# Attention on two images: seam work reordered, and products of the identity while TensorE waits

## The chip, the cores and the metric

The kernel runs on one core of a Trainium2 chip. The metric is the device time of one execution in microseconds, the median of several runs. Five engines run their own instruction streams and meet only at semaphores: TensorE (PE; PEld is its weight load), VectorE (DVE), ScalarE (ACT), GpSimd (POOL) and SyncE (SP), which here issues every DMA.

## The reference

Per image of shape (512, 4096): group norm over 32 groups, then a cross-attention with 1x1 convolutions as projections, then a residual. Cut to what matters:

```
def proj(x, w, g, b): return relu(einsum('oc,bcn->bon', w, x) * g + b)
xf = group_norm(x).reshape(2, 512, 4096)
g_vec = mean(softmax(xf, axis=2) * xf, axis=2)            # one number per channel
kv_in = concat([broadcast(g_vec), xf], axis=1)
q = proj(proj(xf, q_w1, ...), q_w2, ...)                  # 256 channels
k = proj(proj(kv_in, k_w1, ...), k_w2, ...)
v = proj(kv_in, v_w, ...)
attn = softmax(einsum('bcn,bcm->bnm', q, k) / 16, axis=-1)
ctx = einsum('bnm,bcm->bcn', attn, v)
out = x + proj(ctx, o_w, ...)                             # back to 512 channels
```

## The kernel before

It is written without a scheduler: each engine has its own program (`block.tensor`, `block.vector`, ...), and the order in it is the order of the code. Every dependence is a semaphore that one engine raises and another waits for. Nearly every matrix product is made of three: an operand is split into a high part (`_hi`, a rounded copy) and a low part (`_lo`, the rest), and hi x hi, lo x hi and hi x lo are summed in PSUM (`linear`, `three`, all at line 849). ScalarE and GpSimd make most high parts, VectorE most low parts.

An image goes through these stages, with b = 0, 1 the image and blocks of 512 pixels (8 of them, called n):

1. Statistics. For image 0 all eight blocks come in first (1 MB each, `x_img`), VectorE takes their statistics (line 1423), TensorE averages them over a group's channels (`group_means`, `group_variances`, lines 998 and 1003), VectorE and ScalarE make `neg_mean` and `rstd`, by which the weights are scaled into `wq_hi`, `wq_lo`. For image 1 the statistics are gathered during image 0's attention.
2. The query stage. For each block `x_hi` (one of four chunks of 128 channels by ScalarE, three by GpSimd at line 308), `x_lo` (VectorE, line 1073), the first projection `q1` (24 products), ReLU (`finish_q1`), `h_hi`, `h_lo`, the second projection `q2` (12 products), and the store of the result in DRAM. Beside it ScalarE takes exponentials of the image and VectorE sums them (`global_sum`, line 1157) for `g_vec`, and in image 0 takes block maxima (line 1328). Two buffers of `x_hi`, `x_lo` alternate; the odd ones are called `x_hi_odd`, `x_lo_odd`. A ninth block, 0 again, prepares the next stage. In the last four blocks the weights of keys and values are split (`input_weights_low`), then `keys_weights_low`.
3. Keys and values. `k1` of block 0, `q2` of block 7, then the global products (lines 1026 and 1029: `g_vec` times weights, in PSUM banks 7 and 6), from which VectorE makes the biases, then per block four value tiles (`values`, 12 products each) and `k2`. Finishing `k1` needs the bias.
4. Attention, 32 tiles of 128 queries. A tile's scores come in eight pieces through four PSUM banks, VectorE copies them to `probs` with the maximum (line 1192), ScalarE takes exponentials (line 682), VectorE transposes blocks (1205, 1211), SyncE moves each of four chunks by four DMAs to `pt_raw` (454), ScalarE casts it to `pt_hi` (`pt_high`, 690), GpSimd makes `pt_lo` (315), and TensorE multiplies both with the values (918, 922). While tile t is multiplied, tile t + 1 is scored and turned. A copy of scores reuses a chunk of `probs` only once that chunk's DMAs have landed.
5. Output, every four tiles: context divided, transposed on TensorE (932), split, projected (`project_out`, four times 6 products), ReLU by ScalarE (711), residual by GpSimd (`add_residual`, line 270), store. The residual of the third and fourth output reuses the buffers of the first two, so its load of `x` is issued after their stores.

Between the images the last tile's steps of image 0 stand mixed with the first steps of image 1 (`last_step` on each engine). ScalarE, VectorE and GpSimd keep strictly to their order, so an instruction that waits holds all behind it.

## Time and profile before

| | us |
|---|---|
| median of 3 runs (1965.58 to 1970.52) | 1966.88 |
| the profiled execution, its own time | 1970.8 |
| its span, first to last instruction | 1968.9 |
| TensorE busy in the span | 1894.3 (96%) |
| VectorE / ScalarE / GpSimd busy | 1180.2 / 896.6 / 915.1 |
| TensorE waiting for the first statistics | 29.2 |

The profile is of one execution, on the clock of its span. A share of busy time is an average over stages with different limits, so it is read stage by stage; in a row of the timeline the bracket behind an instruction gives how long its engine stood idle before it and what ended the wait. The granted clock is 1.00 at TensorE's upper level of 2.4 GHz and 0.50 at its lower level of 1.2 GHz. Attention takes some 686 us of image 0 and about as much of image 1, the query stages about 80 and 70 us, keys and values about 125 each.

### The profile page before, as it was taken

What the parts mean: (1) busy time and instruction counts of PE and PEld (TensorE: products, weight loads), DVE (VectorE), ACT (ScalarE), POOL (GpSimd) and SP (SyncE); (2) the same over time, 40 slices, a digit from 0 to 9 for tenths busy, and PEclk for the clock granted to TensorE, in tenths of its full rate; (3) what the DMA queues carried; (4) which work ended last, traced back from release to release, by engine and by line L of the source; (5) the groups of instructions that cost most, each with busy time, mean ns of one, the idle gap of its engine ahead of it and who ended that gap; (6) DMA issues with size and microseconds to landing.
All of it is one profiled execution on the core that took longest, in us unless ns stands there. A gap on an engine that the chain in (4) does not pass through costs nothing.

```text
span 1968.9 us, 31014 instructions
## 1 busy us (share of the span) xinstructions
PE 1894.3 (96%) x9656; PEld 1607.6 (82%) x9656; DVE 1180.2 (60%) x2269; ACT 896.6 (46%) x1334; POOL 915.1 (46%) x528
## 2 busy tenths in 40 slices
PE   2989999999999999999979999999999999999998
PEld 1778888888888888888867888888888888888886
DVE  7976675565656565565669667555455555555552
ACT  1754344444344444444458444444434444444443
POOL 1535434444443444444465562454545344444344
PEclk9999999999999999999999999999999999999999
DMA  6122155555454545555762222554444444444443
GB/s 243 43 86 73 50 123 129 132 122 140 105 144 101 144 112 140 121 139 127 215 210 69 92 80 46 118 131 108 126 112 117 107 123 101 123 115 119 119 120 104
DMA packets 223147, 232.75 MB, mean 118 GB/s; under 512 B 21504, under 2 KB 189696, under 8 KB 223104
## 3 DMA queue, kind: packets, MB, share of 16 engines
q1 hardware_dynamic: 223104, 232.23, 44.8%
q8 instruction: 21, 0.34, 0.1%
q14 instruction: 22, 0.18, 0.0%
HBM read 72.76 MB, written 25.17 MB: 50 GB/s over the span
## 4 chain that ended last, share of the span: by engine, by line
PE 85%; DVE 7%; issue 3%; SPq 2%; DMA 2%; POOL 1%; ACT 1%; POOLq 0%; DVEq 0%; ACTq 0%
PE ps L849 51%; PE ps L918 22%; PE ps L922 11%; DVE e_img L1157 1%; SPq L454 1%; DVE x_lo L1073 1%; DVE x_lo_odd L1073 1%; DVE h_lo L1095 1%; DMA x_img<-in_x_dram 1%; PE ps L932 1%; DVE max_part L1328 1%; SPq L396 0%; POOL pt_lo L315 0%; DMA w_raw<-in_w_proj_dram 0%; DMA pt_raw<-probs 0%
## 5 line engine op out<-in xcount | busy, mean ns | idle before, releaser
L315 POOL TENSOR_TENSOR pt_lo<-pt_raw,pt_hi 128x1024 fp32r<-128x1024 f32 x256 | 619.6, 2436 | 781.4 <-ACT pt_hi L690 781.2
L1192 DVE TENSOR_SCALAR_CACHE_REDUCE probs<-ps 128x512 f32<-128x512 f32 x512 | 350.9, 690 | 510.9 <-PE ps L849 502.6
L918 PE MATMUL ps<-v_hl,pt_hi 128*128 128x512 f32 x2048 | 517.9, 395 | 2.0 <-ACT pt_hi L690 2.0
L918 PEld LDWEIGHTS ps<-v_hl,pt_hi 128*128 128x128 f32 x2048 | 368.6, 189 | 69.4 <-ACT pt_hi L690 2.4
L690 ACT CAST pt_hi<-pt_raw 128x1024 fp32r<-128x1024 f32 x256 | 267.3, 1044 | 326.9 <-DMA pt_raw<-probs 311.3
L849 PE MATMUL ps<-k_hi,q_hi 128*128 128x512 f32 x1024 | 399.5, 390 | 0.5 <-DVE probs L1192 0.5
L849 PE MATMUL ps<-k_lo,q_hi 128*128 128x512 f32 x1024 | 398.9, 390 | 0.0
L849 PE MATMUL ps<-k_hi,q_lo 128*128 128x512 f32 x1024 | 398.6, 389 | 0.0
L1205 DVE STREAM_TRANSPOSE probs<-probs 128x1024 f32<-128x1024 f32 x248 | 308.9, 1246 | 112.6 <-ACT probs L682 99.3
L682 ACT ACTIVATE probs<-probs,neg_max 128x1024 f32<-128x1024 f32 x256 | 292.3, 1144 | 41.7 <-DVE neg_max L1217 41.7
L922 PEld LDWEIGHTS ps<-v_hl,pt_lo 128*128 128x128 f32 x2048 | 279.0, 190 | 21.9 <-POOL pt_lo L315 2.1
L922 PE MATMUL ps<-v_hl,pt_lo 128*128 128x256 f32 x2048 | 285.9, 282 | 0.7 <-POOL pt_lo L315 0.7
L704 ACT CAST ct_hi<-ps 128x256 fp32r<-128x256 f32 x64 | 23.8, 372 | 443.5 <-PE ps L932 443.5
L849 PEld LDWEIGHTS ps<-k_hi,q_hi 128*128 128x128 f32 x1024 | 192.4, 188 | 40.6 <-DVE probs L1192 2.1
L849 PEld LDWEIGHTS ps<-k_hi,q_lo 128*128 128x128 f32 x1024 | 192.3, 188 | 40.4
L849 PEld LDWEIGHTS ps<-k_lo,q_hi 128*128 128x128 f32 x1024 | 192.4, 188 | 38.1
L299 POOL TENSOR_SCALAR x_blk<-x_blk,neg_mean,unit 128x256 f32<-128x256 f32 x112 | 78.5, 714 | 100.1 <-DMA x_blk<-in_x_dram 100.1
L270 POOL TENSOR_TENSOR y_out<-y_out,x_res 128x512 f32<-128x512 f32 x60 | 79.6, 1337 | 40.9 <-ACT y_out L711 40.7
L1243 DVE TENSOR_TENSOR q_lo<-q_raw,q_hi 128x256 fp32r<-128x256 f32 x64 | 71.7, 1123 | 7.1 <-ACT q_hi L676 7.1
L849 PE MATMUL ps<-w_hi,x_hi 128*128 128x256 f32 x256 | 72.7, 284 | 0.0
L849 PE MATMUL ps<-w_lo,x_hi 128*128 128x256 f32 x256 | 72.4, 283 | 0.0
L849 PE MATMUL ps<-w_hi,x_lo 128*128 128x256 f32 x256 | 72.4, 283 | 0.0
(145 smaller groups left out, 2176.3 us busy)
## 6 DMA issues: line engine op xcount, KB each, us to landing
pt_raw<-probs SPq DMA_DIRECT2D x1000, 128.0 KB, 2.7
x_res<-in_x_dram SPq DMA_DIRECT2D x96, 256.0 KB, 3.3
x_img<-in_x_dram SPq DMA_DIRECT2D x16, 1024.0 KB, 12.1
out_dram<-y_out SPq DMA_DIRECT2D x60, 256.0 KB, 2.7
x_blk<-in_x_dram SPq DMA_DIRECT2D x28, 512.0 KB, 3.8
q_scratch<-lin SPq DMA_DIRECT2D x32, 256.0 KB, 2.1
q_raw<-q_scratch SPq DMA_DIRECT2D x64, 128.0 KB, 2.5
pt_raw<-turned_first SPq DMA_DIRECT2D x24, 128.0 KB, 2.7
```

The costliest lines, as they stand in the source:

```text
L270: nc.gpsimd.tensor_tensor(row, row, x_res[:, co % 2], ALU.add)\
L299: last = nc.gpsimd.tensor_scalar(x_blk[:, c, cols], x_blk[:, c, cols], neg_mean[:, c:c + 1], unit[:], ALU.add, ALU.mult)
L315: nc.gpsimd.tensor_tensor(pt_lo[:, at].rearrange("p m (a j) -> p m a j", a=NQ), pt_raw[:, c].rearrange("p a m j -> p m a j"), pt_hi[:, at] ...
L682: nc.scalar.activation(probs[:, c + 1], probs[:, c + 1], ACT.Exp, bias=neg_max[:, parity:parity + 1], accum_out=row_sums[:, parity, c:c + ...
L690: nc.scalar.copy(pt_hi[:, place(c, last)].rearrange("p m (a j) -> p m a j", a=NQ), pt_raw[:, c].rearrange("p a m j -> p m a j")).then_inc( ...
L849: last = nc.tensor.matmul(out_ap, w, m, start=(k == 0), stop=(k == n - 1))
L918: nc.tensor.matmul(bank, pt_hi[:, at, k], v_hl[:, m], start=(m == 0), stop=False)
L922: last = nc.tensor.matmul(bank[:, 0:TC], pt_lo[:, at, k], v_hl[:, m, 0:TC], start=False, stop=(m == NT - 1))
L1073: last = nc.vector.scalar_tensor_tensor(out=lo[:, c], in0=x_img[:, c, key_cols(block)], scalar=neg_mean[:, c:c + 1], in1=hi[:, c].bitcast( ...
L1192: nc.vector.tensor_scalar(score_cols(j), ps[:, S_BANK + j % RING_S], SCALE, None, ALU.mult, ALU.max, accum_out=blk_max[:, j:j + 1]).then_i ...
L1205: nc.vector.transpose(probs[:, c].rearrange("p (r m j) -> p r m j", r=NQ, m=KT), probs[:, c + 1].rearrange("p (m r j) -> p r m j", r=NQ, m ...
L1243: nc.vector.tensor_tensor(q_lo[:, slot], q_raw[:, slot], q_hi[:, slot].bitcast(F32), ALU.subtract)\
```

## The change

It moves work at five places and adds some:

- Start: blocks 0 and 7 of image 0 come in as four DMAs of one chunk each, and the constants ahead of block 7; VectorE takes each chunk's statistics as it lands. `vaff`, used later, has a semaphore of its own.
- While it waits for statistics TensorE multiplies the identity with itself into a PSUM bank that nobody reads (16, 3 and 16 times, `keep_busy`), at the start only.
- The first `q1` of an image is two functions: `q1_first` takes the products that need no `x_lo`, chunk by chunk as weights are split, `q1_first_low` the other eight. VectorE makes the weights' low parts ahead of `x_lo`. Between the images `ctx_row` comes ahead of `x_lo` too, and ScalarE does `finish_q1` of the first block ahead of the four outputs.
- `k1` of block 0 waits for each chunk of weights by itself; `keys_weights_low` and `pair_exponents` stand later; the first value tile comes ahead of the global products, which move to banks 3 and 2 and so wait for `q2_out`.
- In the first attention tile of an image ScalarE casts the fourth chunk ahead of the next tile's exponentials. At the very end VectorE adds the residuals instead of GpSimd, and the last two loads go to a part of `probs` of their own (`x_end`), issued when the last transpose is done.

The diff, cut to its core:

```diff
@@ SyncE
+            def load_quarters(n):
+                for c in range(NC):
+                    sp.dma_start(x_img[:, c, key_cols(n)], x[0, c, :, key_cols(n)]).then_inc(quarter_in(n, c), 16)
...
+                else:
+                    sp.wait_ge(turned, START + (b + 1) * (NT * NCH))
+                    load_end(b, blk, 2)
+                    load_end(b, blk, 3)
...
-            for n in range(NBLK):
+            load_quarters(0)
+            for n in range(1, NBLK - 1):
                 load_block(0, n)
             sp.dma_start(aff[:], affine).then_inc(const_in, 16)
-            sp.dma_start(vaff[:], v_affine).then_inc(const_in, 16)
             sp.dma_start(ident[:], ident_in).then_inc(const_in, 16)
             sp.dma_start(group_mean[:], group_in).then_inc(const_in, 16)
+            load_quarters(NBLK - 1)
             load_weights(slice(0, NWQ), wq_in)
+            sp.dma_start(vaff[:], v_affine).then_inc(vaff_in, 16)
@@ ScalarE, step
+                if first:
+                    pt_high(t, 3)
                 exponential(t + 1, (i + 1) % 2, 0)
                 exponential(t + 1, (i + 1) % 2, 1)
-                pt_high(t, 3)
+                if not first:
+                    pt_high(t, 3)
@@ ScalarE, last_step
-                    q2_weights_high(b + 1)
+                    act.wait_ge(wq_in, b * 16 + 32)
+                    act.wait_ge(pv_done, START + (b + 1) * (NT * NCH) - (NCH - SPLIT_CHUNKS))
                     q1_weights_high(b + 1)
                 ctx_part_out(t, 1)
+                if more_images:
+                    q2_weights_high(b + 1)
                 ct_high(t, g * NC, TPB - 1)
...
                     x_high_block(b + 1, 1, 1, x_hi_odd)
+                    finish_q1(b + 1, 0)
@@ ScalarE, image
                 global_exp(b, NPAIR - 1, 2)
+                global_exp(b, NPAIR - 1, 3)
                 finish_q2(b, NBLK - 2)
-                global_exp(b, NPAIR - 1, 3)
@@ TensorE
+            def q1_first(b):
...
+                        if oc == 0:
+                            pe.wait_ge(wq_split, b * NC + c + 1)
+                        nc.tensor.matmul(ps[:, oc], wq_hi[:, WQ1 + c, cols], x_hi[:, c], start=(c == 0), stop=False)
+                        nc.tensor.matmul(ps[:, oc], wq_lo[:, WQ1 + c, cols], x_hi[:, c], start=False, stop=False)
...
+            def q1_first_low(b):
+                pe.wait_ge(xl_ready, START + q_half(b, 0, 1) + 1)
...
                 if more_images:
-                    pe.wait_ge(wq_split, (b + 2) * NC)
-                    q1(b + 1, 0, x_hi, x_lo, range(0, 1))
+                    q1_first(b + 1)
                 turn_context(t, g * NC, TPB - 1)
                 if more_images:
-                    q1(b + 1, 0, x_hi, x_lo, range(1, NO))
+                    q1_first_low(b + 1)
...
-                pe.wait_ge(wkv_split, (b + 1) * (NC + 1))
-                k1(b, 0, True)
+                k1_first(b)
                 q2(b, NBLK - 1)
+                values(b * NBLK, 0)

                 pe.wait_ge(g_ready, b + 1)
+                pe.wait_ge(q2_out, START + results(b, NBLK, 0))
...
+            def keep_busy(times):
+
+                for _ in range(times):
+                    nc.tensor.matmul(ps[:, V_BANK, 0:P], ident[:], ident[:], start=True, stop=True)
+
+            pe.wait_ge(const_in, 48)
+            keep_busy(16)
             group_means(0)
+            keep_busy(3)
             group_variances(0)
-            pe.wait_ge(wq_split, NC)
-            q1(0, 0, x_hi, x_lo)
+            keep_busy(16)
+            q1_first(0)
+            q1_first_low(0)
@@ VectorE
+                finish_context(t, 1)
+                if more_images:
                     x_low_block(b + 1, 0, 0, x_hi, x_lo)
-                finish_context(t, 1)
                 ct_low(t, TPB - 1)
...
+                else:
+                    for co in range(NC):
+                        add_residual((b + 1) * NBLK - 1, co)
...
+                    if n == NBLK - 1:
+                        input_weights_low(b, NC - 1)
                     global_sum(b, pair, c)
                     global_sum(b, pair, c + 1)
-                    if n >= NBLK - NC:
+                    if NBLK - NC <= n < NBLK - 1:
                         input_weights_low(b, n - NBLK + NC)
-                    if n == NBLK - 1:
-                        keys_weights_low(b)
-                        pair_exponents(b)
                 q1_low(b, NBLK - 1)
+                pair_exponents(b)
...
                 last.then_inc(g_ready, 1)
+                keys_weights_low(b)
...
             coefficients(0)
+            q_weights_low(0)
             x_low_block(0, 0, 0, x_hi, x_lo)
-            q_weights_low(0)
```

In the built programs the order at three of these places is as follows; names in brackets are the semaphores that an instruction waits for. TensorE between the images, before; `wq` are the query weights, `x_hi` and `x_lo` the next image's first block, `ctx_row` the last context:

```order
L849 MATMUL ps<-x_hi,wq_hi 128x512 [waits q1_out,xl_ready,wq_split]
L849 MATMUL ps<-x_hi,wq_lo 128x512
L849 MATMUL ps<-x_lo,wq_hi 128x512
...
L932 MATMUL ps<-ident,ctx_row 128x128 [waits ct_split,ctx_ready]
...
L849 MATMUL ps<-x_hi,wq_hi 128x512 [waits q1_out,xl_ready]
...
L849 MATMUL ps<-ct_hi,wo_hi 128x512 [waits o_relu,ct_split]
```

and now:

```order
L912 MATMUL ps<-x_hi,wq_hi 128x512 [waits wq_split,xh_ready,q1_out]
L913 MATMUL ps<-x_hi,wq_lo 128x512
L912 MATMUL ps<-x_hi,wq_hi 128x512 [waits wq_split,xh_half]
...
L999 MATMUL ps<-ident,ctx_row 128x128 [waits ct_split,ctx_ready]
...
L920 MATMUL ps<-x_lo,wq_hi 128x512 [waits xl_ready]
L920 MATMUL ps<-x_lo,wq_hi 128x512 x7
L883 MATMUL ps<-ct_hi,wo_hi 128x512 [waits o_relu,ct_split]
```

The wait for `x_lo` (`xl_ready`) moved from ahead of all 24 products to behind 16 of them and behind the context's transposes. VectorE at the same place, before:

```order
L1088 SCALAR_TENSOR_TENSOR wq_lo<-w_raw,rstd,wq_hi 128x256 [waits wq_hi_done] x3
L1073 SCALAR_TENSOR_TENSOR x_lo<-x_img,neg_mean,x_hi 128x512 [waits xh_ready,xl_ready]
L1073 SCALAR_TENSOR_TENSOR x_lo<-x_img,neg_mean,x_hi 128x512 [waits xh_half] x3
L1231 SCALAR_TENSOR_TENSOR ctx_row<-ps,row_inv,ctx_part 128x256 [waits ct_ready,part_ready]
L1237 TENSOR_TENSOR ct_lo<-ps,ct_hi 128x2x128 [waits ct_hi_done]
```

and now:

```order
L1168 SCALAR_TENSOR_TENSOR wq_lo<-w_raw,rstd,wq_hi 128x256 [waits wq_hi_done] x3
L1311 SCALAR_TENSOR_TENSOR ctx_row<-ps,row_inv,ctx_part 128x256 [waits ct_ready,part_ready]
L1153 SCALAR_TENSOR_TENSOR x_lo<-x_img,neg_mean,x_hi 128x512 [waits xh_ready,xl_ready]
L1153 SCALAR_TENSOR_TENSOR x_lo<-x_img,neg_mean,x_hi 128x512 [waits xh_half] x3
L1317 TENSOR_TENSOR ct_lo<-ps,ct_hi 128x2x128 [waits ct_hi_done]
```

`ctx_row` moved ahead of the four parts of `x_lo`. ScalarE in the first attention tile, before; `pt_in3` is the landing of the fourth chunk's DMAs, `probs` the next tile's exponentials:

```order
L690 CAST pt_hi<-pt_raw 128x1024 [waits pv_done,pt_in2]
L682 ACTIVATE probs,row_sums<-probs,neg_max 128x1024 [waits inv_ready,max_ready]
L682 ACTIVATE probs,row_sums<-probs,neg_max 128x1024
L690 CAST pt_hi<-pt_raw 128x1024 [waits pv_done,pt_in3]
L682 ACTIVATE probs,row_sums<-probs,neg_max 128x1024 x2
L690 CAST pt_hi<-pt_raw 128x1024 [waits pv_done,pt_in1]
```

and now:

```order
L715 CAST pt_hi<-pt_raw 128x1024 [waits pv_done,pt_in2]
L715 CAST pt_hi<-pt_raw 128x1024 [waits pv_done,pt_in3]
L707 ACTIVATE probs,row_sums<-probs,neg_max 128x1024 [waits inv_ready,max_ready]
L707 ACTIVATE probs,row_sums<-probs,neg_max 128x1024 x3
L715 CAST pt_hi<-pt_raw 128x1024 [waits pv_done,pt_in1]
```

The cast of the fourth chunk moved from between the exponentials to ahead of them, and all four exponentials now stand behind its wait for a DMA.

## Rows read from the trace of the kernel before

**Rows 1.** Windows view, by stage: busy us PE, PEld, DVE, ACT, POOL; clock; DMA.

```profile
54.00:117.00 63.00, 54.95 (x229) 41.62 (x227) 62.78 (x88) 50.33 (x85) 28.41 (x19) 1.00 0.14 50
274.00:960.00 686.00, 686.00 (x3479) 583.63 (x3478) 403.28 (x817) 303.12 (x465) 317.39 (x145) 1.00 0.51 128
1022.00:1080.00 58.00, 53.86 (x235) 43.65 (x234) 56.74 (x88) 50.72 (x85) 40.65 (x21) 1.00 0.23 84
```

**Rows 2.** Timeline of the start: start, length, engine, line, operation, [idle before <- what ended it].

```profile
25.35 2.47 DVE L1423 BATCH_NORM_STATS2 bn_part<-x_img 128x6 f32<-128x512 f32 x4 [0.24 <-DMA x_img<-in_x_dram]
26.59 0.20 ACT L830 ACTIVATE small<-ident 128x1 f32<-128x1 f32 x1 [24.57 <-DMA group_mean<-in_group_dram]
29.22 0.56 PE L998 MATMUL ps<-small,group_mean 128*128 128x4 f32 x2 [29.22 <-DVE small L1302]
33.63 4.59 DVE L1073 SCALAR_TENSOR_TENSOR x_lo<-x_img,neg_mean,x_hi 128x512 fp32r<-128x512 f32 x4
50.49 1.65 DVE L1095 TENSOR_TENSOR h_lo<-lin,h_hi 128x512 fp32r<-128x512 f32 x2 [3.25 <-ACT h_hi L595]
```

**Rows 3.** Timeline between the images, four engines, by engine.

```profile
1000.96 0.77 PE L849 MATMUL ps<-x_hi,wq_hi 128*128 128x512 f32 x1 [6.90 <-issue]
...
996.77 4.08 DVE L1073 SCALAR_TENSOR_TENSOR x_lo<-x_img,neg_mean,x_hi 128x512 fp32r<-128x512 f32 x4
...
1017.66 1.38 DVE L1095 TENSOR_TENSOR h_lo<-lin,h_hi 128x512 fp32r<-128x512 f32 x2 [7.33 <-ACT h_hi L595]
...
1010.32 0.78 ACT L711 ACTIVATE y_out<-ps,aff 128x512 f32<-128x512 f32 x1 [3.12 <-PE ps L849]
...
1018.43 1.77 POOL L270 TENSOR_TENSOR y_last<-y_last,x_res 128x512 f32<-128x512 f32 x1 [0.53 <-DMA x_res<-in_x_dram]
1020.18 3.74 POOL L308 TENSOR_SCALAR x_hi<-x_img,neg_mean,unit 128x512 fp32r<-128x512 f32 x3
```

**Rows 4.** Windows view of three short stretches, for TensorE's pace and clock.

```profile
39.86:45.57 5.71, 5.71 (x13) 4.51 (x14) 5.71 (x6) 0.12 (x1) 0.00 (x0) 1.00 0.00 0
45.57:48.36 2.79, 2.79 (x12) 2.26 (x11) 1.61 (x3) 0.66 (x1) 0.00 (x0) 1.00 0.00 0
117.70:121.10 3.40, 3.40 (x9) 2.62 (x9) 3.37 (x8) 1.28 (x3) 0.00 (x0) 0.51 0.83 242
```

**Rows 5.** Timeline of TensorE from queries to keys and values, both images.

```profile
116.94 0.50 PE L849 MATMUL ps<-x_hi,w_hi 128*128 128x512 f32 x1 [3.28 <-DVE w_lo L1171]
...
126.83 1.84 PE L1026 MATMUL ps<-g_vec,wg_raw 128*128 128x1 f32 x16
128.53 1.97 PE L1029 MATMUL ps<-wg_raw,g_wide 128*128 128x256 f32 x8
...
136.16 0.49 PE L849 MATMUL ps<-h_hi,w_hi 128*128 128x512 f32 x1
...
1078.12 0.50 PE L849 MATMUL ps<-x_hi,w_hi 128*128 128x512 f32 x1 [2.18 <-DVE w_lo L1171]
```

**Rows 6.** VectorE's sums at line 1157, 50 to 70 us: ns min/median/max.

```profile
L1157 DVE SCALAR_TENSOR_TENSOR e_img<-e_img,x_img x4: 1211/1220/3415, 56.9 to 69.7; 128x1024 f32<-128x1024 f32 x4
```

**Rows 7.** Timeline of image 1's first attention tile, SyncE, ScalarE, VectorE, TensorE.

```profile
1216.41 5.12 SPq L454 DMA_DIRECT2D pt_raw<-turned_first  x8
...
1223.86 1.05 ACT L690 CAST pt_hi<-pt_raw 128x1024 fp32r<-128x1024 f32 x1 [1.25 <-DMA pt_raw<-turned_first]
1226.53 1.16 ACT L682 ACTIVATE probs<-probs,neg_max 128x1024 f32<-128x1024 f32 x1 [1.61 <-DVE neg_max L1217]
...
1238.29 0.69 DVE L1192 TENSOR_SCALAR_CACHE_REDUCE probs<-ps 128x512 f32<-128x512 f32 x1 [4.44 <-DMA pt_raw<-probs]
...
1229.89 2.11 PE L918 MATMUL ps<-v_hl,pt_hi 128*128 128x512 f32 x8 [1.00 <-ACT pt_hi L690]
```

**Rows 8.** Timeline of the end, ScalarE and GpSimd.

```profile
1961.54 0.78 ACT L711 ACTIVATE y_last<-ps,aff 128x512 f32<-128x512 f32 x1 [0.58 <-PE ps L849]
...
1963.71 2.60 POOL L270 TENSOR_TENSOR y_last<-y_last,x_res 128x512 f32<-128x512 f32 x2 [2.75 <-DMA x_res<-in_x_dram]
```

More of the change, by code:

```diff
@@ L474, in store_out @@
                     .then_inc(y_stored[co], 16)
-                if co + 2 < NC:
+                if co + 2 < NC and not end:
                     load_res(b, blk, co + 2)
@@ L837, in _ @@
             x_high_block(0, 1, 1, x_hi_odd)
+            finish_q1(0, 0)
             with act.Fori(0, BATCH - 1) as b:
@@ L1025, in image @@
                     for c in range(NC):
[L1026 removed]
+                        nc.tensor.matmul(ps[:, 3, 8 + oc:9 + oc], wg_raw[:, c, oc * P:(oc + 1) * P], g_vec[:, c:c + 1],
                                          start=(c == 0), stop=(c == NC - 1))
                 for c in range(NC):
[L1029 removed]
+                    last = nc.tensor.matmul(ps[:, 2, 0:TC], g_wide[:, c], wg_raw[:, NC + c], start=(c == 0),
                                             stop=(c == NC - 1))
                 last.then_inc(glob_ready, 1)
[L1033 removed]
+                for u in range(1, TPB):
+                    values(b * NBLK, u)
+                pe.wait_ge(glob_done, b + 1)
+                values_k2(b, 0, TPB)
+                k1(b, 1)
+                with pe.Fori(1, NBLK - 1) as blk:
                     values_k2(b, blk)
[L1035 removed]
+                    k1(b, blk + 1)
                 values_k2(b, NBLK - 1)
```

96 lines of the change are left out of this document (68 added, 28 removed).

## The prediction

> **What bounds the kernel now.** I read the busy shares by stage first, then the stretches in which TensorE stands still, then what the other engines do there. In both attention stages TensorE is the bound: it is busy in all 686.00 us of the longest stretch [rows 1], so nothing in the change can shorten those. In the stage that projects queries it is not: there VectorE is busy 62.78 of 63.00 us in image 0 and 56.74 of 58.00 us in image 1, TensorE only 54.95 and 53.86 [rows 1]. So a TensorE wait inside the query stage costs nothing by itself; what counts there is when VectorE's chain starts and where it stands still. VectorE stands still 3.25 us at the start, for the first `h_hi` [rows 2], and 7.33 us between the images [rows 3]. The seams are the places to look at: the start, the passage from queries to keys and values, the first attention tile, the passage between the images, the end.
>
> **The start.** TensorE gets the group means at 29.22, VectorE begins the low parts at 33.63 and TensorE the first projection at 39.86 [rows 2, 4]. That projection runs at half speed at first: 13 products in 5.71 us (0.44 each), then 12 in 2.79 (0.23 each); the granted clock of those two rows reads 1.00, but a later stretch that reads 0.51 has the same spacing, nine in 3.40 us [rows 4]. With the weights' low parts first and the low products last, the first block of 24 products no longer waits for all of `x_lo`: 16 of them run while VectorE makes it, and the block ends about 2 us after it, at about 41.5 instead of 48.36. So `h_hi`, which waits for that block, is there before VectorE has finished what now stands ahead of the wait, and the 3.25 us go. The products of the identity make the clock irrelevant here: half speed would end the block at 43.5, which VectorE's chain hides as well.
> What the identity products cost is the other side. The constants now stand ahead of the last block in the queue. They came at 26.59, 1.2 us behind block 7 (25.35), and the blocks land 2.71 us apart (2.47 of statistics and 0.24 of wait) [rows 2]; without `vaff` they come some 0.6 us behind block 6, at about 23.2. Sixteen fp32 products of 128 columns follow: 16 instructions of one column take 1.70 us, 0.106 each, two to a product, and eight of 256 columns start 0.20 apart (128.53 to 130.15) [rows 5], so a product of 128 costs about 0.22 us at full and 0.44 at half speed. If the clock rises after some 5 us, as above, the sixteen end at 23.2 + 11 x 0.44 + 5 x 0.22 = 29.2. The quartered last block brings the statistics from 29.2 to about 27.7 (three quarters of VectorE's 2.47 us of statistics fall before the last quarter lands), but TensorE is then still in its sixteen: 1.5 us are won and given back. What stays is two small products at full instead of half speed, 0.3 us each: 0.6 us. Ends: 2.1 us won if the sixteen are done early, 1.4 lost if all run at half speed (7.0 us). The next three and sixteen lie beside VectorE's small steps and need no price unless they too run at half speed (then 0.4 and nothing). One more thing moves: GpSimd's 3.48 us product of the value weights now comes under VectorE's `max_part` rather than under its `e_img` sums, one of which took 3.42 us instead of 1.22 beside it [rows 6]. That is 2.2 us at most, nothing at least; I take 1.0. **Start: 3.25 + 0.6 + 1.0 = 4.85 us.** The extra six DMA issues of SyncE and the later `vaff` I price at nothing: the same bytes come in the same order, and SyncE's next reader is the centring after 30 us; at 0.64 us an issue [rows 7] the loss of that cover would be 3.8 us.
> The Trainium skill (SBUF — State Buffer, section "Who interferes with whom") says that a VectorE instruction with two SBUF inputs and a GpSimd instruction that reads SBUF exclude each other for a whole instruction. The 3.42 against 1.22 us agrees with it. By it alone, since `max_part` has one input, the term would be 2.2, not 1.0, and the sum 1.2 us better.
>
> **From queries to keys and values.** In image 0 TensorE stands still 3.28 us, to 116.94 [rows 5], until VectorE has done two sums (1.22 each [rows 6]), the last chunk's `w_lo` and the keys'. Now the last chunk's alone stands there, ahead of the sums, and only the fourth chunk's products wait for it, so the projection starts at 113.7. No gap, so no fall of the clock either: in the stretch to 121.10 it was granted 0.51 [rows 4], and the 36 products from 116.94 to 126.83 took 9.89 us [rows 5] instead of 36 x 0.227 = 8.17. The first value tile (12 x 0.118 = 1.42 us) moves ahead of the global products: these start at 113.7 + 8.17 + 1.42 = 123.3 instead of 126.83. TensorE had no wait for `g_vec` there; by the same steps, less the keys' `w_lo`, I put `g_vec` at 122.6 and the end of the added wait for `q2_out` at 122.9, both just in time; if later, the term falls by as much. Behind the global products the chain through bias, ReLU, `h_hi`, `h_lo` is 6.0 us long, from 130.15 to 136.16 [rows 5], and only three value tiles (4.27 us) cover it now instead of four, so TensorE waits 1.75 us there; the chain sets the time: **3.5 us**. In image 1 the gap is 2.18 us [rows 5] and the clock did not fall, so 2.18 - 1.42 = **0.8 us**.
>
> **First attention tile of each image.** ScalarE now casts the fourth chunk of tile 0 before the exponentials of tile 1. TensorE's wait of 1.00 us before that chunk [rows 7] goes. But the cast waits for a DMA, and four exponentials are queued behind it, for which VectorE's transposes, the next DMAs and VectorE's copies of the next scores wait. Chunk 2's DMAs were all issued by 1221.53 and landed at 1223.86 [rows 7], 2.33 us later; chunk 3's four follow at 0.6 us each, to 1224.1, and land at about 1226.4. The cast takes 1.05, so the exponentials start at 1227.5 instead of 1226.53 [rows 7]. VectorE already waits 4.44 us for the end of that chain (1238.29 [rows 7]), and TensorE's scores wait for these copies because four banks hold them. So TensorE arrives earlier and waits longer: the end moves by the delay of the exponentials, **1.0 us lost in each image**. Ends: 1.4 lost if the DMA is late; 1.4 won if the copies do not set the pace.
>
> **Between the images.** TensorE is idle 6.90 us before 1000.96, until `x_lo` ends [rows 3], then runs at half speed. Now 16 products need only `wq_lo` (from about 994.7) and are done by 998.7; `ctx_row` (0.47) stands ahead of `x_lo`, which takes its 4.08 us from 996.8 to 1000.9 as before [rows 3]; the context's transposes lie under it. Eight low products end at 1002.8, the first of four projections 1.36 later, and ScalarE's first output is at 1004.3 instead of 1010.32 [rows 3]: 6.0 us. Its `finish_q1`, for which TensorE waited behind the projections, now stands ahead of the outputs, so TensorE is further ahead still. VectorE, which bounds the stage that follows, is not: its next `x_lo` needs GpSimd's `x_hi`, and GpSimd does that only behind the four residuals, whose last two wait for a load that starts when the first two are stored (1018.43, then `x_hi` at 1020.18 [rows 3]). That chain hangs on the first output. **6.0 us**, with the rest of TensorE's lead left as an idle wait. Ends: 6.5 if the residual no longer waits 0.53 us for its load, 4.3 if the clock falls in the 2 us gap before the low products (eight products and some of the projection at twice 0.227).
>
> **The end.** The last output leaves ScalarE at 1961.54 + 0.78 [rows 8]; GpSimd's last two residuals start at 1963.71, after the wait for their load, and end at 1966.31 [rows 8]; the span ends 2.6 later. With the load done early and an addition on VectorE of at most 0.83 us (1.65 for two such instructions [rows 2]) the last ends at 1963.15: **3.2 us**. The two loads pass on SyncE's queue behind the last transposes' DMAs, with nothing queued behind them but stores that come 15 us later.
>
> **Sum.** 4.85 + 3.5 + 0.8 - 2.0 + 6.0 + 3.2 = 16.35 us: 1970.8 to 1954.5 for the profiled execution. That execution lies 3.9 us above the median of 1966.88, inside the runs' spread of 1965.58 to 1970.52, and no single stage tells why, so I take the same difference from the median: 1966.88 - 16.35 = 1950.5.
>
> **Rivals.** (1) The first tile's gap closes for good: copies do not bind, 2.0 + 2 x 1.4 better, 1945.7. For it: the wait of 1.00 us is plain. Against: the copies' 4.44 us wait for a DMA. (2) The identity products hold TensorE: they never reach full speed before the means, or their weight loads do not hide behind the columns, 0.85 us each at half speed. Then the sixteen end at 30.2 to 36.8 and the start loses 2 to 8 us: 1952.5 to 1958.5. Against it: the 256-column products at 0.20 us, load included [rows 5]. (3) The change does not do what it says in the stages that VectorE bounds: the leads at the start and between the images are taken back by VectorE and only passage and end remain, less the first tile: 3.5 + 0.8 + 3.2 - 2.0 = 5.5, 1961.4. Against it: the idle 3.25 and 7.33 us of VectorE are real [rows 2, 3]. (4) Slower: TensorE's earlier blocks let GpSimd's `x_hi` start earlier and meet VectorE's two-input instructions in every one of the 16 query blocks. One met sum cost 2.2 us [rows 6]; from 16.35 / 16 = 1.02 us a block the gain is gone, and at 2.2 the kernel takes 1950.5 + 16 x 2.2 = 1985.7. Against it: VectorE bounds these stages already, so after the first two blocks the engines stand to each other as before.
>
> **How the numbers follow.** Forecast, 1947 to 1956: 0.66. (1): 0.12. (2): 0.12. (3): 0.07. (4): 0.03. The range for 8 in 10 takes in the bounds of the start (1.5 better, 2 worse), of the first tile and of the gap's clock (1.7 worse), and most of (1) and (2): 1944 to 1958. A measurement of this kernel tells about 0.3%, 5.9 us, from no change: faster than 1961.0 hold the forecast, (1), (2) and part of (3), 0.91; same 0.06; slower 0.03.
>
> **What would show it.** Right: group means still near 29; VectorE without the 3.25 us wait; no fall of the clock near 118; global products near 3.5 us earlier against the end of the query stage; exponentials of tile 1 a microsecond later and a longer wait of TensorE in the third tile's scores; between the images one gap of 2 us instead of 6.9, and a wait of 2 to 3 us before the third query block; last addition right behind the last output. Wrong: means at 30 or later, a VectorE wait in the query stage's steady part, or sums of 3.4 us in many blocks.

## The result, and the profile after

The changed kernel takes 1959.44 us (median of 9 runs, 1956.49 to 1964.76), the kernel before 1968.31 beside it (9 runs, 1965.58 to 1970.52). The ratio is 0.9959, 95% interval 0.995 to 0.9968: 0.41% faster. Forecast were 1950.5 us and a range of 1944 to 1958; the median lies 1.4 us above that range, and the gain of 8.9 us is about half of the 16.35 in the sum. The forecast also started 1.4 us too low, from 1966.88, the median of three runs.

Yet the profiled execution spans 1954.8 us against 1968.9, 14.1 us less: it lies 2.7 us under its kernel's median (1956.76), that of before 2.5 us above (1970.8). So I read several traces of both kernels. Marks that exist in each cut the span; the middles of both attention stages take 516.08 us in every trace and are left out (a whole attention stage is some 755 us; the 686 us of [rows 1] are a window within it). The marks: VectorE's second block of `h_lo` (its third instruction), the first score, a context product in the seventh tile, one in the 29th, in image 1 the third block of `h_lo`, the first score, the seventh and the 29th tile, the end.

| us, by trace | before 1st | 2nd | 3rd | changed 1st | 2nd | gain of means | forecast |
|---|---|---|---|---|---|---|---|
| start | 61.40 | 60.83 | 60.43 | 58.93 | 59.98 | 1.4 | 4.85 |
| queries to keys, image 0 | 177.23 | 177.11 | 176.98 | 173.94 | 173.73 | 3.3 | 3.5 |
| first tiles, image 0 | 166.19 | 166.18 | 166.16 | 167.44 | 167.45 | -1.3 | -1.0 |
| between the images | 116.67 | 112.46 | 113.71 | 110.67 | 113.71 | 2.1 | 6.0 |
| queries to keys, image 1 | 160.92 | 160.96 | 163.07 | 160.77 | 160.10 | 1.2 | 0.8 |
| first tiles, image 1 | 166.92 | 165.81 | 166.72 | 166.76 | 168.27 | -1.0 | -1.0 |
| end | 87.45 | 88.88 | 87.52 | 84.17 | 84.17 | 3.8 | 3.2 |
| span | 1968.93 | 1964.38 | 1966.74 | 1954.84 | 1959.56 | 9.5 | 16.35 |

The means' 9.5 us agree with the medians' 8.9. Two terms are far off: the start and the passage between the images.

The start of the changed kernel, from the timeline of VectorE, SyncE and TensorE (columns as in [rows 2]):

```profile
10.32 2.47 DVE L1520 BATCH_NORM_STATS2 bn_part<-x_img 128x6 f32<-128x512 f32 x4 [2.81 <-DMA x_img<-in_x_dram]
...
33.81 0.70 DVE L1417 TENSOR_TENSOR rstd<-small 128x4 f32<-128x4 f32 x1
35.17 3.43 DVE L1168 SCALAR_TENSOR_TENSOR wq_lo<-w_raw,rstd,wq_hi 128x256 fp32r<-128x256 f32 x4 [0.66 <-ACT wq_hi L602]
...
48.73 1.28 DVE L1175 TENSOR_TENSOR h_lo<-lin,h_hi 128x512 fp32r<-128x512 f32 x2
...
55.13 2.72 DVE L1237 SCALAR_TENSOR_TENSOR e_img<-e_img,x_img 128x1024 f32<-128x1024 f32 x1
...
0.75 1.81 SPq L413 DMA_DIRECT2D x_img<-in_x_dram  x4
2.61 9.74 SPq L408 DMA_DIRECT2D x_img<-in_x_dram  x6
...
24.52 6.05 PE L1129 MATMUL ps<-ident 128*128 128x128 f32 x32 [24.52 <-DMA group_mean<-in_group_dram]
30.41 0.28 PE L1064 MATMUL ps<-small,group_mean 128*128 128x4 f32 x2
```

The wait of 3.25 us ahead of `h_lo` [rows 2] is gone. VectorE's step that the means wait for ends at 30.05 us and the means start at 30.41, because TensorE is still in its sixteen products of the identity. But the second block's statistics start at 10.32 us, `rstd` ends at 34.51 (33.59 before), and a new wait of 0.66 us stands ahead of `wq_lo`, since its first operand comes from ScalarE. The long sum beside GpSimd is still there, 2.72 us instead of 3.42 [rows 6]. Against the first trace of before, 0.9 us are lost up to `rstd` and 0.66 behind it, 3.25 are won at `h_lo` and 0.7 at the sums: 2.4 of the 2.47 in the table.

The passage from queries to keys in image 0, TensorE's timeline, answers to [rows 5]:

```profile
111.09 0.47 PE L943 MATMUL ps<-x_hi,w_hi 128*128 128x512 f32 x1
...
121.00 1.92 PE L1093 MATMUL ps<-g_vec,wg_raw 128*128 128x1 f32 x16
...
130.60 0.47 PE L883 MATMUL ps<-h_hi,w_hi 128*128 128x512 f32 x1 [1.54 <-POOL h_lo L288]
```

No wait ahead of the keys' projection; the global products stand 5.83 us earlier, 2.4 of them from the start; the wait behind them was forecast at 1.75 and is 1.54.

The first attention tile of image 0 (ScalarE, VectorE, TensorE; compare [rows 7] of image 1):

```profile
261.33 1.05 ACT L715 CAST pt_hi<-pt_raw 128x1024 fp32r<-128x1024 f32 x1 [1.40 <-DMA pt_raw<-probs]
262.28 1.15 ACT L707 ACTIVATE probs<-probs,neg_max 128x1024 f32<-128x1024 f32 x1
...
273.21 0.69 DVE L1272 TENSOR_SCALAR_CACHE_REDUCE probs<-ps 128x512 f32<-128x512 f32 x1 [4.13 <-DMA pt_raw<-probs]
...
273.97 0.50 PE L883 MATMUL ps<-k_hi,q_hi 128*128 128x512 f32 x1 [1.68 <-DVE probs L1272]
```

The exponentials stand behind the cast, and TensorE waits in the fifth score block instead of at the fourth chunk.

Between the images (VectorE, TensorE, GpSimd; [rows 3]):

```profile
981.25 2.26 DVE L1403 TENSOR_TENSOR small<-small 128x4 f32<-128x4 f32 x1
983.54 2.26 DVE L1404 TENSOR_TENSOR small<-small,mean_var 128x4 f32<-128x4 f32 x1
...
985.85 0.39 PE L1069 MATMUL ps<-small,group_mean 128*128 128x4 f32 x2 [2.60 <-DVE small L1404]
...
1014.83 0.49 PE L883 MATMUL ps<-x_hi,wq_hi 128*128 128x512 f32 x1 [2.64 <-DVE x_lo L1153]
...
976.39 9.38 POOL L327 TENSOR_TENSOR pt_lo<-pt_raw,pt_hi 128x1024 fp32r<-128x1024 f32 x4 [4.15 <-ACT pt_hi L715]
```

The 6.90 us are gone, the forecast wait ahead of the third query block is there (2.64), and 2.60 us stand where 0.6 had: TensorE waits for two steps of VectorE on four numbers a partition, each 2.26 us beside GpSimd's low parts.

The end ([rows 8]), ScalarE and VectorE: the last addition follows the last output at once.

```profile
1950.74 0.78 ACT L736 ACTIVATE y_last<-ps,aff 128x512 f32<-128x512 f32 x1 [0.58 <-PE ps L883]
...
1951.54 0.69 DVE L1375 TENSOR_TENSOR y_last<-y_last,probs 128x512 f32<-128x512 f32 x1 [0.66 <-ACT y_last L736]
```

### The profile page after: what moved, and what is told of

It reads as the page before. It is cut to its first block, busy times and chain, and to the rows that moved or that the text cites. A ratio compares the mean times of both kernels' runs of the same rounds, so it can differ in the third digit from the quotient of the medians.

```text
span 1954.8 us, 31149 instructions
## 1 busy us (share of the span) xinstructions
PE 1899.7 (97%) x9726; PEld 1613.3 (83%) x9726; DVE 1184.7 (61%) x2273; ACT 896.6 (46%) x1334; POOL 909.5 (47%) x524
## 4 chain that ended last, share of the span: by engine, by line
PE 87%; DVE 5%; SPq 2%; DMA 2%; issue 2%; ACT 1%; POOL 1%; DVEq 0%; ACTq 0%; POOLq 0%
PE ps L883 51%; PE ps L985 23%; PE ps L989 12%; SPq L470 1%; DVE x_lo L1153 1%; DVE max_part L1421 1%; PE ps L999 1%; DMA pt_raw<-probs 1%; DVE e_img L1237 1%; DVE x_lo_odd L1153 1%; POOL pt_lo L327 0%; SPq L408 0%; DMA group_mean<-in_group_dram 0%; DVE h_lo L1175 0%; DMA w_raw<-in_w_proj_dram 0%
```

## The experiments

All times are medians; "ratio" is to the kernel before beside them (medians 1968.1 to 1968.9).

**The same kernels again.** No edit.

> The changed kernel once more. Its profiled execution spans 1954.8 us against 1968.9 (14.1 us less), but its median of nine runs is only 8.9 us below that of the kernel before. Theory A, the clock: between runs of one kernel the time differs by TensorE stretches at half speed, which come behind short gaps in some runs and not in others; then spans go with the granted clock, about 2 us for each 0.001 (0.994 near 1963, 0.999 near 1955), and a profiled run with a lower clock shows half-speed stretches behind gaps that the first profile passed at full speed (130.6, 274, 986, 1085 or 1228 us). Theory B, the load: the spread comes from transfers or another engine; then runs of equal clock differ by several us and a slower profile shows longer waits without half-speed stretches.

Measured: 1960.25 us (5 runs, 1958.23 to 1963.10), ratio 0.9961 (0.9946 to 0.9976). The trace spans 1959.6, 4.7 us more than the first, and here is the clock, by windows (length; busy PE, PEld, DVE, ACT, POOL; granted clock; DMA):

```profile
985.00:989.70 4.70, 1.90 (x14) 1.60 (x13) 4.21 (x6) 1.52 (x4) 4.70 (x4) 1.00 1.02 366
989.80:993.10 3.30, 3.30 (x12) 2.83 (x11) 2.44 (x8) 1.71 (x4) 0.98 (x2) 0.50 1.05 388
993.20:996.50 3.30, 3.30 (x22) 2.93 (x21) 0.39 (x1) 0.07 (x1) 0.00 (x0) 1.00 1.05 387
1084.00:1088.70 4.70, 2.95 (x24) 2.77 (x23) 3.51 (x5) 3.39 (x4) 2.77 (x3) 1.00 0.01 2
1088.80:1092.10 3.30, 3.30 (x9) 2.64 (x8) 3.17 (x4) 0.85 (x1) 0.00 (x0) 0.50 0.25 50
1228.00:1232.00 4.00, 1.71 (x8) 1.10 (x6) 0.57 (x1) 0.79 (x1) 0.00 (x0) 1.00 0.84 196
1232.20:1235.40 3.20, 3.20 (x8) 2.52 (x9) 2.04 (x4) 2.61 (x5) 3.07 (x2) 0.50 0.84 198
```

Three stretches at half clock, each in TensorE's work behind a wait (2.80, 1.75 and 2.47 us). The first trace passed its waits at these places (2.60, 1.79 and 1.72) at 1.00 and, apart from its last half microsecond, fell once, at 1015.6 in the VectorE-bound query stage; no loss is seen there. Over the changed kernel's 14 runs the spans go with the clock, as theory A says: 1954.8 to 1956.8 us at 0.999, 1957.1 to 1961.2 at 0.997, 1962.9 at 0.994. By stages it is less clear: the passage between the images takes 3.0 us more, of which the 3.41 us at half clock can explain 1.7; the first tiles of image 1 take 1.5 more, half of it the longer wait; the stage with the second stretch is 0.7 shorter all the same. Theory B keeps a part: 1.05 us of the difference is the start, 0.66 because the loads came later and 0.37 because the identity products held the means longer (the sixteen end at 31.60). The Trainium skill (TensorE: Matmul & The Clock Gate, Part 1) says of the ramp at a kernel's start that the number of slow products varies from run to run of one kernel. These two traces show the like in mid-kernel, one fall against three.

> The kernel before, for a second trace. The trace that the prediction was made on ran 1970.8 us; the median of 11 later runs is 1968.1. If the clock makes the spread, a run near the median shows fewer or other half-speed stretches than the three inside that trace (40.5 and 117.8 at the start and the passage, 998.4 between the images), and the same waits; the stages then take the same time within 0.3 us wherever the clock is the same. If another cause makes it, a stage differs at the same clock.

Measured: 1966.43 us. The wait of 6.90 us is not there:

```profile
985.30 2.25 DVE L1310 TENSOR_TENSOR small<-small 128x4 f32<-128x4 f32 x1
987.59 2.27 DVE L1311 TENSOR_TENSOR small<-small,mean_var 128x4 f32<-128x4 f32 x1
...
989.91 0.39 PE L1003 MATMUL ps<-small,group_mean 128*128 128x4 f32 x2 [2.61 <-DVE small L1311]
...
998.02 0.47 PE L849 MATMUL ps<-x_hi,wq_hi 128*128 128x512 f32 x1 [0.45 <-issue]
```

Here two small steps are long, as after the change, where the first trace had one; TensorE's contexts end 3.5 us later (997.56 against 994.06), and `x_lo` ends 2.9 us earlier (997.92 against 1000.86). In the first trace the query weights landed 1.1 us later (ScalarE's cast of them starts at 993.56 against 992.46), and VectorE's `wq_lo` and `x_lo` ran beside GpSimd's `x_hi_odd` (994.26 to 997.33; in the second trace from 997.76) and took 6.2 us instead of 4.3. So the stage differs by more than the clock. Three falls of the clock stand in this trace too, the second behind the 2.61 us.

> The kernel before, for a third trace. From the last context of image 0's steady part to the second query block of image 1 the first trace took 116.7 us, with TensorE's wait of 6.90 us, the second 112.5, with a wait of 2.61 before the variances, 0.45 in the place of the 6.90 and a fall of the clock. Theory of the prediction: the 6.90 us stand in the kernel before as a rule; then this trace has a wait of 5 us or more there and 115 us or more for the passage. Rival: it stood in that one execution; then this trace has under 2 us there and 111 to 114 for the passage.

Measured: 1968.70 us, 113.71 for the passage, no wait there, 2.63 ahead of the variances. The rival holds.

**The start.**

> The changed kernel without its 35 products of the identity. Theory of the prediction: TensorE's speed at the start is hidden by VectorE. The group means come 0.4 us earlier (they stood behind the identity products), the first projection runs at half speed at first and ends near 44.7 instead of 43.4 us, its relu and h_hi are still done by 47, before VectorE needs them at 48.7, and the query stage ends the same or 0.4 us earlier: a time between 0.4 us less and 0.3 us more. Rival: the products keep the clock that the first block needs; without them h_lo of the first block waits again and the kernel loses 2 to 4 us.

```diff
-            keep_busy(16)
             group_means(0)
-            keep_busy(3)
             group_variances(0)
-            keep_busy(16)
```

Measured: 1962.06 us (7 runs), ratio 0.9971 (0.9959 to 0.9982). From the end of `rstd` to the second block's `h_lo` it took 24.76 us against 24.42 to 24.69 in the ten traces with the products: at most 0.3 us, at the edge of what the prediction's theory allows and far from the rival's 2 to 4. Ahead of `rstd` the products can cost: the means start 0.10 us behind VectorE's step that they wait for here, and 0.05 to 0.79 us behind it with them. The median is 1.8 us above that of the changed kernel's second set of runs, with overlapping intervals; its trace has five half-speed stretches between 125 us and the last outputs, where the kernels do not differ. Whether that is chance stays open.

> The changed kernel with its first and last input blocks loaded whole, as before; the constants still stand ahead of the last block. Theory of the prediction: the quarters let three quarters of the last block's statistics pass before the last quarter lands, so without them the statistics end at about 29.7 instead of 28.75 us and the start is 0 to 1.0 us longer. Rival, from the new trace: the quarters slow the load (0.31 MB less had arrived by 24 us than before, 0.8 us at 0.385 MB/us), so that with whole blocks the statistics end near 28.2 and the start is 0.5 us shorter.

```diff
-QUARTERED = (0, NBLK - 1)
+QUARTERED = ()
-            load_quarters(0)
-            for n in range(1, NBLK - 1):
+            for n in range(NBLK - 1):
...
-            load_quarters(NBLK - 1)
+            load_block(0, NBLK - 1)
```

Measured: 1959.64 us, ratio 0.9957 (0.9944 to 0.9971), start 58.37 against 58.93 and 59.98. The rows below are the second and the last block's statistics; they end at 28.34, as the rival said.

```profile
9.06 2.47 DVE L1519 BATCH_NORM_STATS2 bn_part<-x_img 128x6 f32<-128x512 f32 x4 [0.24 <-DMA x_img<-in_x_dram]
...
25.87 2.47 DVE L1519 BATCH_NORM_STATS2 bn_part<-x_img 128x6 f32<-128x512 f32 x4 [0.72 <-DMA x_img<-in_x_dram]
```

This trace also shows the added wait for `q2_out` ahead of the global products. ScalarE's last ReLU of the queries waits for an earlier store and ends at 122.01, and TensorE starts behind it:

```profile
120.56 1.45 ACT L631 ACTIVATE lin<-ps,aff 128x512 f32<-128x512 f32 x2 [4.25 <-DMA q_scratch<-lin]
...
122.11 1.92 PE L1092 MATMUL ps<-g_vec,wg_raw 128*128 128x1 f32 x16 [1.69 <-issue]
```

The clock falls behind this wait, at 124.22; `old_end` below has a wait of 1.50 us and a fall at the same place.

> The changed kernel with only the last input block in quarters; the first is loaded whole. Theory from the traces: quartering the first block is what delays the load (second block's statistics at 10.3 to 11.6 us in four traces with it, at 9.06 and 9.08 without), and quartering the last one is worth what the prediction said. Then the statistics end near 26.9 us against 28.75 to 30.0 with both in quarters and 28.3 with neither, rstd near 32.5, and the kernel takes 2 us less than with both and 1 us less than with neither. Theory of the prediction (quarters of the first block cost nothing): the same time as the changed kernel. Rival: the quarters of the last block come late too (more transfers at once), and the statistics end at 28 or later.

```diff
-QUARTERED = (0, NBLK - 1)
+QUARTERED = (NBLK - 1,)
-            load_quarters(0)
-            for n in range(1, NBLK - 1):
+            for n in range(NBLK - 1):
```

Measured: 1959.02 us, ratio 0.9949 (0.9935 to 0.9963); start 57.70, the second block's statistics at 9.07, the last ones' end at 27.52: 0.8 us ahead of whole blocks, 0.6 later than expected, because VectorE does the last two blocks without a pause. In the six traces with the first block whole the second block's statistics start at 8.96 to 9.28 us, in the eight with it in quarters at 10.0 to 11.6. That quartering the first block delays the load is shown; the median is 1.2 us under the changed kernel's second set of runs, of the 2 expected and with overlapping intervals.

**The first attention tile.**

> The changed kernel with the exponentials of tile 1 again ahead of the last cast of tile 0 in the first attention tile of each image. Theory of the prediction: the moved cast delays the exponentials and with them the scores, 1.0 us in each image, so 2.0 us less here. From the new trace: image 0 lost 1.2 us, image 1 won 0.2, so 1.0 us less here, all in image 0. Rival: the moved cast removed TensorE's wait of 1.0 us, and undoing it costs 1 to 2 us.

```diff
-                if first:
-                    pt_high(t, 3)
                 exponential(t + 1, (i + 1) % 2, 0)
                 exponential(t + 1, (i + 1) % 2, 1)
-                if not first:
-                    pt_high(t, 3)
+                pt_high(t, 3)
```

Measured: 1959.00 us, ratio 0.9953 (0.9940 to 0.9967); the first tiles take 166.37 and 165.66 us, 1.1 less in each image than in the first trace. The exponentials of tile 1 start 28.50 and 27.76 us after their image's first score instead of 29.41 and 28.77, and TensorE's wait in the fifth score block (1.68 us in image 0) is gone. The prediction's 1.0 us a tile holds.

**The small steps and the waits.**

> The changed kernel with the deviation and its square in PSUM, so that none of VectorE's three small steps ahead of the group variances reads two inputs from SBUF (one more instruction of 0.2 us). Theory X: two of them take 2.26 us each instead of 0.16 because they meet GpSimd's low parts of the probabilities; now they take 0.2, TensorE's wait of 2.6 us before the variances falls under 0.5, its clock does not fall behind it, and the passage between the images is 2 to 4 us shorter: median 1955.5 to 1958. Rival: the steps are long for another reason (their waits for one another, or GpSimd's whole work), and stay at 2.26 us each: median 1959 to 1961.

```diff
-                stat(b, 3, nc.vector.tensor_tensor(small[:, 4], mean_var[:, :, 0], mean_g[:], ALU.subtract))
-                stat(b, 4, nc.vector.tensor_tensor(small[:, 4], small[:, 4], small[:, 4], ALU.mult))
-                nc.vector.tensor_tensor(small[:, 3], small[:, 4], mean_var[:, :, 1], ALU.add).then_inc(stat_var, 1)
+                off, square = ps[:, S_BANK, 8:8 + NC], ps[:, S_BANK, 16:16 + NC]
+                nc.vector.tensor_tensor(off, mean_var[:, :, 0], ps[:, S_BANK, 0:NC], ALU.subtract)
+                stat(b, 3, nc.vector.tensor_tensor(small[:, 4], mean_var[:, :, 0], ps[:, S_BANK, 0:NC], ALU.subtract))
+                stat(b, 4, nc.vector.tensor_tensor(square, off, small[:, 4], ALU.mult))
+                nc.vector.tensor_tensor(small[:, 3], square, mean_var[:, :, 1], ALU.add).then_inc(stat_var, 1)
```

Measured: 1956.81 us, ratio 0.9939 (0.9925 to 0.9952), 3.4 us under the changed kernel's second set of runs, with overlapping intervals.

```profile
977.90 1.76 DVE L1395 COPY small<-mean_var 128x4 f32<-128x4 f32 x1
...
982.19 0.17 DVE L1405 TENSOR_TENSOR ps<-ps,small 128x4 f32<-128x4 f32 x1
982.40 0.16 DVE L1406 TENSOR_TENSOR small<-ps,mean_var 128x4 f32<-128x4 f32 x1
...
983.93 0.28 PE L1069 MATMUL ps<-small,group_mean 128*128 128x4 f32 x2
...
977.24 9.47 POOL L327 TENSOR_TENSOR pt_lo<-pt_raw,pt_hi 128x1024 fp32r<-128x1024 f32 x4 [4.36 <-ACT pt_hi L715]
```

Beside the same work of GpSimd the steps take 0.16 us, the wait of 2.60 is gone, and the clock did not fall behind it. Theory X's cause is shown. The Trainium skill (SBUF — State Buffer, "Who interferes with whom") has the rule that an instruction of VectorE with two inputs in SBUF contends with one of GpSimd that reads SBUF, and that one with a single such input does not, outside the modes in which it uses both of its ports; the two steps agree, down to four numbers a partition. One input is not always safe here: the `COPY` of four numbers has one, and still takes 1.76 us, until GpSimd's first instruction ends (979.64), against 0.17 at the start of the kernel. The passage takes 110.18 us: only 0.5 less than the first changed trace, 1.8 less than the mean of the eight traces with the new order and the steps in SBUF (see `old_seam`). What is next late is the weights' load (ScalarE waits 3.3 us for it) and `x_lo`.

> The changed kernel with products of the identity in TensorE's remaining waits: 8 before the group variances between the images, 5 before the first second projection of the keys, 5 before the fifth score block of the first attention tile, 4 and 3 around the last context's transposes. Each group takes 0.9 to 1.9 us and is shorter than the wait that it stands in, so the waits' ends do not move. Theory A (the clock falls behind these gaps in some runs, and each fall costs 1.5 us or more): no half-speed stretch behind them, a profiled execution near 1954 us, all runs within 4 us of each other, a median of 1955 to 1957. Theory B (the spread has another cause, or the clock falls anyway): median 1959 to 1961 and the spread of 5 to 8 us as before; each group could also hold TensorE up, with 1 to 3 us more.

```diff
+                        keep_busy(8, 3)
                         group_variances(b + 1)
...
+                keep_busy(5, 3)
                 values_k2(b, 0, TPB)
...
+                    if first and j == 4:
+                        keep_busy(5, 6)
                     score(t + 1, (i + 1) % 2, j)
...
+                if not more_images:
+                    keep_busy(4, 3)
                 turn_context(t, g * NC, TPB - 1)
                 if more_images:
                     q1_first_low(b + 1)
+                else:
+                    keep_busy(3, 3)
```

Measured: 1957.53 us (1957.45 to 1959.17), ratio 0.9941 (0.9928 to 0.9955). The mean granted clock is 0.999 in four of five runs (0.997 to 0.999 in the changed kernel's five), the runs lie within 1.7 us, and the stretches behind the filled waits stay at 1.00:

```profile
987.10:990.40 3.30, 3.30 (x19) 2.95 (x20) 2.02 (x8) 0.98 (x3) 2.18 (x3) 1.00 1.04 382
...
1231.10:1234.40 3.30, 2.82 (x12) 2.00 (x12) 3.30 (x9) 0.54 (x1) 3.30 (x3) 1.00 0.38 94
```

Of theory A the stretches and the spread came out; the profiled execution took 1957.50 us, not some 1954, and the median is 0.5 us above 1957. The median is 2.7 us under the changed kernel's second set of runs, with overlapping intervals. At a granted clock of 0.999 the spans are 1955.6 to 1956.7 us here and 1954.8 to 1956.8 in the changed kernel: at the same clock the filled waits win nothing, which fits a gain by the clock. Against it stands one run here, at 0.997, with the shortest span, 1954.2. So it is likely, not shown, that the falls make most of the spread and 2 to 3 us of the median.

**The seam and the end undone.**

> The changed kernel with its passage between the images as before: the first projection in the old order and behind all of x_lo, the context's last step behind x_lo, the second weights' cast ahead, the first relu behind the outputs. Theory of the prediction: 6.0 us more (1965 to 1967). From two traces of each kernel (114.6 us on the mean before, 112.2 after): 2.4 us more (1961 to 1964). Rival: nothing, since GpSimd's residuals and x_hi set the next query block in either order (1959 to 1961).

```diff
-                    q1_first(b + 1)
+                        linear(oc, wq_hi, wq_lo, WQ1, NC, oc, x_hi, x_lo, q1_ready)
...
+                    x_low_block(b + 1, 0, 0, x_hi, x_lo)
                 finish_context(t, 1)
-                if more_images:
-                    x_low_block(b + 1, 0, 0, x_hi, x_lo)
```

Measured: 1961.35 us (5 runs), ratio 0.9965 (0.9951 to 0.9978): 1.1 us more than the changed kernel's 1960.25, with overlapping intervals. The passage takes 112.75 us; the two traces of the changed kernel have 110.67 and 113.71. All eight traces with the new order and the small steps in SBUF take 110.41 to 113.71 us, 112.0 on the mean; the three of the kernel before and this one 112.46 to 116.67, 113.9 on the mean, and 113.0 without the first. So the reordering between the images is worth some 1 to 2 us, not 6.

> The changed kernel with its end as before: the last four residuals on GpSimd, the last two input rows loaded when the first outputs are stored. Theory of the prediction: 3.2 us more, all of it behind the last output of ScalarE (median 1962.5 to 1964; without a fall of the clock 87.45 us from the last steady context to the end instead of 84.17). Rival: part of it is hidden by the store, and it costs under 1.5 us.

```diff
-                    for co in range(NC):
-                        add_residual(b * NBLK + NBLK - 1, co, True)
+                for co in range(NC):
+                    add_residual(b * NBLK + NBLK - 1, co, True)
...
-                    load_end(b, blk, 2)
-                    load_end(b, blk, 3)
```

Measured: 1962.89 us (6 runs), ratio 0.9969 (0.9957 to 0.9981), 2.6 more than 1960.25, with overlapping intervals. Its end takes 89.41 us, with a fall of the clock before the last outputs; without one the kernel before has 87.45 and 87.52, the changed one 84.17: 3.3 us. With a fall the old end takes 89.41 and 88.88 (`before_again`), the new one 85.7 to 85.8 in three traces: 3.1 to 3.7.

**A version of the better parts.**

> The changed kernel with what the runs so far showed to be shorter: the first input block whole and the last in quarters, the cast order of the first attention tile as before, the deviation and its square in PSUM, products of the identity before the keys' first second projection and around the last context. If the terms add up: 1.4 us for the load, 1.2 for the cast, 3.4 for the statistics, 1 for the clock, so 1953 to 1955 against 1960; if they cover each other, 1956 to 1957.

The edits are those of `last_quarters`, `old_cast_order`, `stats_psum` and the second and last two groups of `fill_gaps`. Measured: 1954.15 us (1951.55 to 1955.91), ratio 0.9925 (0.9912 to 0.9939), 5.3 us under the changed kernel's first median and 6.1 under its second; that is in the range for terms that add up. Its passage between the images takes 108.57 us.

## Why the prediction was wrong

- **Start: wrong, 4.85 against 1.4.** The step that failed is "the extra six DMA issues of SyncE and the later `vaff` I price at nothing". The four quarters of block 0 take SyncE 1.81 us to issue, at the very front where nothing covers it, and the next block's statistics start 0.7 to 2.6 us later (10.0 to 11.6 against 8.96 to 9.28). The quarters of the last block win 0.8, not 1.5. I also overlooked the wait of 0.66 us that `wq_lo` has once it stands first. And the 3.25 us were 2.66 and 2.05 in the other two traces of before. GpSimd's product still meets a sum (2.72 to 3.33 us in the traces with identity products, 3.42 before), so of its 1.0 us 0.1 to 0.7 came. On the means of the table 1.4 us are lost up to the end of `rstd`, where 0.6 were to be won, and 2.8 won behind it, where 4.25 were. That VectorE's wait goes was right. The means came at 30.41 and 31.44, not 29.2, which the prediction names as a sign of being wrong.
- **Queries to keys: right in the main.** 3.5 forecast, 3.3 measured in two traces, with the wait behind the global products. All eleven traces with the new order take 173.66 to 176.78 us, 174.5 on the mean, so 2.6 us are won. The forecast had the end of the wait for `q2_out` "just in time"; in two traces it cost 1.69 and 1.50 us, and in these and two more the clock fell at 124 to 130 us. No run undoes this passage; the evidence is three traces against eleven. In image 1, where no fall of the clock stands in the stage, before has 160.92 and 160.96, the new order 159.68 to 160.77 in nine traces, 160.1 on the mean: 0.9 against the 0.8 forecast; the 1.2 in the table holds a fall of the clock in the third trace of before.
- **First tile: right.** -1.0 forecast, 1.1 by undoing it. Rival (1) falls.
- **Between the images: wrong, 6.0 against 2.1.** The step that failed is the first: "TensorE is idle 6.90 us before 1000.96". That wait stood in one of three executions, and half of it is that TensorE came early: in 11 of the 12 traces whose steps lie in SBUF two of VectorE's small steps meet GpSimd, TensorE waits 2.6 to 3.4 us for them earlier in the seam (0.83 where identity products fill the wait), and little is left to win at the place that the change repairs. The twelfth, with one, is the trace that I predicted from. The other half is its late `x_lo`, of which 1.1 us are the weights' landing. The first traces of the two kernels differ by just 6.0 us here; that is luck, as the wait ahead of the low products was 0.65 us, not 2, and 2.60 stood at the variances.
- **End: right**, 3.2 forecast, 3.3 without a fall of the clock; the two terms of the cost, load and addition, were not taken apart.
- **The clock: missed.** "No gap, so no fall of the clock" holds at its place. But waits of 1.5 to 2.8 us are left elsewhere, the clock of the changed kernel falls behind one or another of them in some traces and not in others, and I priced none: the median with them filled is 2.7 us lower. The kernel before has such falls too, so two single traces can overstate the difference.
- **The anchor.** I shifted the whole difference from a traced execution to a median of three. That kept the gain at 16.35, while 3 to 4 us of it were that execution's own passage between the images (116.67 against 113.71 and 112.46). The median of three was 1.4 us under that of nine (1968.31), which adds as much to the miss.
- **Rivals.** (2) happened at its lower edge: the sixteen end at 30.57 and 31.60 us and hold the means by 0.36 and 0.73, not by 2 to 8. (3) and (4) did not happen: VectorE did not take the lead at the start back (2.4 us earlier from the second query block to the end of the stage in the first trace), sums of 3.4 us did not spread. The time lies nearest to (3)'s 1961.4, but not by its mechanism. Much of the real shortfall, terms that one trace had made up, was none of my cases, and the range was too narrow for it.

## What to carry to other kernels

A wait is a term of a sum only if it stands in more than one trace; two traces of the kernel before would have shown 112.5 beside 116.7 us. Splitting the first transfer cost 0.7 to 2.6 us here, when nothing ran yet to cover it; splitting the last one won 0.8. Where a chain of tiny VectorE steps runs beside GpSimd, look at how many of their inputs lie in SBUF and how long each takes in the trace, and keep TensorE's waits filled or short if the work behind them is TensorE's.

## What the hardware showed beyond the expected

- A step of VectorE on 128x4 elements took 2.26 us beside GpSimd's 2.4 us instruction and 0.16 with one input in PSUM. A `COPY` of the same size with one input in SBUF took 1.2 to 2.3 us between the images in twelve of fourteen traces and 0.17 in the other two.
- TensorE's clock fell to 0.50 behind waits of 1.75 to 2.80 us in one trace and stayed at 1.00 behind waits of 1.72 to 2.60 at the same places in another.
- Four DMAs of 256 KB in the place of the first of 1 MB delayed the next block's statistics by 0.7 to 2.6 us, though they hold the same bytes. The next block is issued 1.36 us later for them (2.61 against 1.25 us); why the delay is less than that in one trace and more in others is open.
